# Expert results added into four planes by the scatter DMA

### Which function is being tuned?

```python
# after x = x + attention(layernorm(x)); h = layernorm(x): 2048 tokens x 256
shared = sigmoid(h @ shared_expert_gate_w.T) * ((silu(h @ shared_gate_w.T) * (h @ shared_up_w.T)) @ shared_down_w.T)
probs = softmax(h @ router_w.T)                      # 64 experts
top_vals, top_idx = lax.top_k(probs, 8)
top_vals = top_vals / sum(top_vals)
comb = zeros((T, E)).at[arange(T)[:, None], top_idx].add(top_vals)
for each expert e:                                   # gate_up: 256 -> 2 x 64, down: 64 -> 256
    g, u = split(h @ gate_up[e].T)
    expert_out += ((silu(g) * u) @ down[e].T) * comb[:, e]
return x + expert_out + shared
```

### What does the change do?

Each list row carries the token's unnormalised weights and its token number. An expert tile takes from a row the weight that belongs to the tile's expert (`share`; 0 for a filler row) and ScalarE multiplies by it when it copies the result out of PSUM. The scatter adds rows to the plane numbered tile mod 4, at the row of the token; filler rows go to 128 spare rows of the plane. Each scatter waits until the one four tiles before has landed. Four planes of 2,176 rows of 1 KB are cleared by SyncE's queue in steps 12 to 15 of routing. The last stage reads four rows of each token, adds them on VectorE, and multiplies by one factor for each token; TensorE and ScalarE's arithmetic are gone from it.

```diff
-ROW = C + 2 * TOPK
+ROW = C + 2 * TOPK + 1
+PLANES = 4
...
-    results = nc.dram_tensor("results", [N * TOPK, C], F32).ap()
+    results = nc.dram_tensor("results", [PLANES * (N + P), C], F32).ap()
...
+                if 12 <= s < 12 + PLANES:
+                    sp.dma_start(results[(s - 12) * (N + P):(s - 11) * (N + P), :].rearrange("(p n) c -> p n c", p=P),
+                                 filler[:, 0:C].rearrange("p (o c) -> p o c", o=1).broadcast_to([P, T + 1, C])
+                                 ).then_inc(cleared, 16)
...
+                if later(s, PLANES):
+                    w = (u - PLANES) % U
+                    pool.wait_ge(stored[w], (s - PLANES - w) * (16 // U) + 16)
+                    hold(pool, passed)
                 pool.indirect_dma_start(
                     out=results, out_offset=bass.IndirectOffsetOnAxis(ap=goes[u][:, 0:1], axis=0),
-                    in_=made[u][:, :], in_offset=None, bounds_check=N * TOPK - 1, oob_is_err=False
+                    in_=made[u][:, :], in_offset=None, compute_op=ALU.add
                 ).then_inc(stored[u], 16)
...
-                    sp.wait_ge(*dve_to.past(s - U, "sum"))
+                    sp.wait_ge(*dve_to.past(s - U, "goes"))
...
-                    nc.scalar.copy(made[v][:, :], ps_o[b][:, :]).then_inc(*act_o.up("o"))
+                    act.wait_ge(*dve_to.past(s - 4, "sum"))
+                    nc.scalar.activation(made[v][:, :], ps_o[b][:, :], ACT.Copy, scale=share[:, v:v + 1]).then_inc(*act_o.up("o"))
...
-                    dve.wait_ge(*dve_to.past(s, "sum"))
                     if later(s, U):
                         dve.wait_ge(stored[u], (s - u) * (16 // U))
-                    dve.tensor_scalar(goes[u][:, :], goes_f[:, u:u + 1], BIG, None, ALU.add
+                    dve.tensor_scalar(goes[u][:, :], rows[u][:, ROW - 1:ROW], float(u % PLANES * (N + P)), None, ALU.add
                                       ).then_inc(*dve_to.up("goes"))
...
-        by_tile = results.rearrange("(n p k) c -> n p k c", p=P, k=TOPK)
+        by_tile = results.rearrange("(k n p) c -> n p k c", p=P, k=PLANES)
...
+                sp.dma_start(got[u][:, :, :], by_tile[s]).then_inc(loaded[u], 16)
...
+                dve.tensor_tensor(pair[b][:, :, :], got[u][:, 0:2, :], got[u][:, 2:4, :], ALU.add
+                                  ).then_inc(*summed.up("pair"))
+                dve.wait_ge(*summed.past(s, "pair"))
+                dve.tensor_tensor(both[b][:, :], pair[b][:, 0, :], pair[b][:, 1, :], ALU.add
+                                  ).then_inc(*summed.up("both"))
+                dve.wait_ge(*summed.past(s, "both"))
+                dve.scalar_tensor_tensor(out=acc[:, s, :], in0=both[b][:, :], scalar=factor[:, s:s + 1],
+                                         in1=acc[:, s, :], op0=ALU.mult, op1=ALU.add).then_inc(*summed.up("out"))
```

More of the change, by code:

```diff
@@ L32 @@
 BEHIND = 4
-BIG = float(1 << 20)
 class Steps:
@@ L103, in moe_block @@
             ident=sb("ident", [P, P]),
-            weights=sb("weights", [P, T, TOPK]),
+            weights=sb("weights", [P, T, TOPK + 1]),
             esum=sb("esum", [P, T]),
@@ L109, in moe_block, with route @@
         )
-        route(nc, keep, lists, x_tiles, keys_in, vals_in, gate_up, down, shared_in, shared_down)
+        route(nc, keep, lists, results, x_tiles, keys_in, vals_in, gate_up, down, shared_in, shared_down)
         experts(nc, keep, lists, results)
         combine(nc, keep, results, out_tiles)
-def route(nc, k, lists, x_tiles, keys_in, vals_in, gate_up, down, shared_in, shared_down):
+def route(nc, k, lists, results, x_tiles, keys_in, vals_in, gate_up, down, shared_in, shared_down):
     acc, ident, weights, esum = k["acc"], k["ident"], k["weights"], k["esum"]
@@ L137, in route @@
         base_f = sb("base_f", [P, E])
-        dest = sb("dest", [P, T, TOPK])
         chosen = sb("chosen", [P, 2, E], BF16)
@@ L210, in route @@
         const_fill = sem("const_fill")
-        const_dest = sem("const_dest")
+        const_token = sem("const_token")
+        cleared = sem("cleared")
         const_table = sem("const_table")
@@ L303, in _ @@
                                  ).then_inc(filled, 16)
+                if 12 <= s < 12 + PLANES:
+                    sp.dma_start(results[(s - 12) * (N + P):(s - 11) * (N + P), :].rearrange("(p n) c -> p n c", p=P),
+                                 filler[:, 0:C].rearrange("p (o c) -> p o c", o=1).broadcast_to([P, T + 1, C])
+                                 ).then_inc(cleared, 16)
             sp.wait_ge(filled, 8 * 16)
+            sp.wait_ge(cleared, PLANES * 16)
             sp.wait_ge(gu_loaded, T * 16)
@@ L388, in _ @@
                     if e == 0:
-                        act.wait_ge(const_dest, 1)
-                    nc.scalar.copy(row[e % UR][:, C + TOPK:ROW], dest[:, e, :]).then_inc(*act_d.up("dest"))
+                        act.wait_ge(const_token, 1)
+                    act.wait_ge(*dve_c.past(e, "top"))
+                    nc.scalar.copy(row[e % UR][:, C + TOPK:ROW], weights[:, e, :]).then_inc(*act_d.up("dest"))
                 if d is not None:
@@ L579, in _ @@
                     dve.wait_ge(*act_e.past(e, "exp"))
-                    dve.max(weights[:, e, :], ex[:, :]).then_inc(*dve_c.up("top"))
+                    dve.max(weights[:, e, 0:TOPK], ex[:, :]).then_inc(*dve_c.up("top"))
                 if d is not None:
@@ L585, in _ @@
                     dve.wait_ge(*dve_c.past(e, "top"))
-                    dve.match_replace(marked[:, :], weights[:, e, :], ex[:, :], -1.0).then_inc(*dve_c.up("marked"))
+                    dve.match_replace(marked[:, :], weights[:, e, 0:TOPK], ex[:, :], -1.0).then_inc(*dve_c.up("marked"))
                 if d is not None:
@@ L590, in _ @@
                 if e is not None:
-                    dve.max_index(idx[:, :], weights[:, e, :], ex[:, :]).then_inc(*dve_c.up("index"))
+                    dve.max_index(idx[:, :], weights[:, e, 0:TOPK], ex[:, :]).then_inc(*dve_c.up("index"))
                 if b is not None:
@@ L727, in _ @@
             link(pool.memset(filler[:, :], 0.0))
-            pool.memset(filler[:, C:C + TOPK], -1.0).then_inc(const_fill, 1)
-            pool.iota(dest[:, :, :], [[P * TOPK, T], [1, TOPK]], base=-int(BIG), channel_multiplier=TOPK,
-                      allow_small_or_imprecise_dtypes=True).then_inc(const_dest, 1)
+            pool.memset(filler[:, C:C + TOPK], -1.0)
+            pool.iota(filler[:, ROW - 1:ROW], [[0, 1]], base=N, channel_multiplier=1,
+                      allow_small_or_imprecise_dtypes=True).then_inc(const_fill, 1)
+            pool.iota(weights[:, :, TOPK], [[P, T]], base=0, channel_multiplier=1,
+                      allow_small_or_imprecise_dtypes=True).then_inc(const_token, 1)
             pool.iota(steps16[:, :], [[P, T]], base=0, channel_multiplier=0, allow_small_or_imprecise_dtypes=True)
@@ L778, in experts @@
         junk = sb("junk", [P, U, TOPK])
-        goes_f = sb("goes_f", [P, U])
+        share = sb("share", [P, U])
         goes = [sb(f"goes{u}", [P, 1], I32) for u in range(U)]
@@ L915, in step @@
                         out=junk[:, u, :], in0=rows[u][:, C:C + TOPK], scalar=tile_exp_f[:, at(s)],
-                        in1=rows[u][:, C + TOPK:ROW], op0=ALU.is_equal, op1=ALU.mult,
-                        accum_out=goes_f[:, u:u + 1]).then_inc(*dve_to.up("sum"))
+                        in1=rows[u][:, C + TOPK:C + 2 * TOPK], op0=ALU.is_equal, op1=ALU.mult,
+                        accum_out=share[:, u:u + 1]).then_inc(*dve_to.up("sum"))
                 if live(s, 3, TILES):
@@ L941, in combine, with sb @@
 def combine(nc, k, results, out_tiles):
-    acc, weights, ident = k["acc"], k["weights"], k["ident"]
+    acc, weights = k["acc"], k["weights"]
     with ExitStack() as ctx:
+        def sb(name, shape):
+            return ctx.enter_context(nc.sbuf_tensor(f"combine_{name}", shape, F32))
         def sem(name):
@@ L947, in combine @@
         U = 4
[L948 to L957, removed]
+        got = [sb(f"got{u}", [P, PLANES, C]) for u in range(U)]
+        pair = [sb(f"pair{u}", [P, 2, C]) for u in range(2)]
+        both = [sb(f"both{u}", [P, C]) for u in range(2)]
+        probs = sb("probs", [P, T, TOPK])
+        factor = sb("factor", [P, T])
+        loaded = [sem(f"loaded{u}") for u in range(U)]
+        summed = Steps(sem("summed"), "pair", "both", "out")
+        divided = Steps(sem("divided"), "softmax", "probs", "total", "inverse", "factor")
         stored = sem("stored")
         block = ctx.enter_context(nc.Block())
-        by_tile = results.rearrange("(n p k) c -> n p k c", p=P, k=TOPK)
+        by_tile = results.rearrange("(k n p) c -> n p k c", p=P, k=PLANES)
         @block.sync
@@ L966, in _ @@
                 if s >= U:
[L967 to L971, removed]
+                    sp.wait_ge(*summed.past(s - U, "pair"))
+                sp.dma_start(got[u][:, :, :], by_tile[s]).then_inc(loaded[u], 16)
```

(26 more changed lines are left out.)

### What did one profiled run look like?

The page is one execution under the profiler, slowest core; times in us unless marked ns, Lnnn a source line. Parts: engine busy times, 40 slices in busy tenths (PEclk is TensorE's granted clock), DMA queues, the critical chain, the costliest instruction groups (busy, mean ns, idle before and its releaser), DMA issues. The chain is left out here.

```text
span 581.0 us, 15349 instructions
## 1 busy us (share of the span) xinstructions
PE 446.3 (77%) x2918; PEld 331.7 (57%) x2919; DVE 353.4 (61%) x1706; ACT 321.7 (55%) x986; POOL 319.9 (55%) x346
## 2 busy tenths in 40 slices
PE   3668898896989744219889999999989989805886
PEld 1334443453444322109878898888888988803665
DVE  3565576566476644516667777777777777703565
ACT  2345556555446443307667677777776767603553
POOL 4001577577467655724677777777777777740000
PEclk9898899899889966558899999999999999956999
DMA  9123689869656644426666766666666654108995
GB/s 281 71 92 99 215 279 342 272 226 307 199 177 210 214 145 149 139 82 194 177 186 176 210 189 204 183 190 194 186 191 188 192 161 114 39 0 285 377 415 225
DMA packets 72641, 112.93 MB, mean 194 GB/s; under 512 B 13002, under 2 KB 56218, under 8 KB 72608
## 3 DMA queue, kind: packets, MB, share of 16 engines
q1 hardware_dynamic: 53360, 74.21, 42.4%
q0 software_dynamic: 15360, 34.66, 16.3%
q10 hardware_dynamic: 3888, 3.67, 1.9%
HBM read 66.85 MB, written 54.00 MB: 208 GB/s over the span
## 5 line engine op out<-in xcount | busy, mean ns | idle before, releaser
L809 POOL DMA_INDIRECT results<-experts_made,experts_goes x192 | 187.4, 976 | 76.9 <-DVE experts_junk L914 33.8
L747 POOL DMA_INDIRECT lists<-route_row,route_pos x128 | 126.4, 987 | 118.1 <-DVE acc L637 48.8
L866 PE MATMUL experts_ps_gu<-w_gu,experts_rows_t 128*128 x768 | 126.0, 287 | 0.2
L866 PEld LDWEIGHTS experts_ps_gu<-w_gu,experts_rows_t 128*128 128x128 f32 x768 | 101.9, 193 | 5.6 <-issue 1.4
L888 ACT COPY experts_rows_t<-experts_ps_t 128x256 f32<-128x256 f32 x192 | 71.8, 374 | 40.2 <-PE experts_ps_t L858 40.1
L899 ACT COPY experts_made<-experts_ps_o 128x256 f32<-128x256 f32 x192 | 71.5, 372 | 26.7 <-PE experts_ps_o L876 18.1
L858 PE MATMUL experts_ps_t<-ident,experts_rows 128*128 128x128 f32 x384 | 75.3, 279 | 12.6 <-DMA experts_rows<-lists 12.6
L430 PE MATMUL route_ps_s<-route_keys,route_q_t 128*128 128x512 f32 x128 | 73.3, 702 | 10.8 <-issue 6.4
L875 PE MATMUL experts_ps_o<-w_dn,experts_hid_hi 128*128 x192 | 73.2, 381 | 7.4 <-DVE experts_hid_lo L920 6.4
L852 PE MATMUL experts_ps_h<-ident,experts_hid 128*128 128x128 f32 x192 | 53.5, 279 | 12.7 <-DVE experts_hid L926 7.8
L926 DVE TENSOR_TENSOR experts_hid<-experts_silu,experts_ps_gu 128x128 f32<-128x128 f32 x192 | 54.0, 281 | 12.9 <-ACT experts_silu L893 9.0
(11 more groups left out here) (136 smaller groups left out, 623.4 us busy)
## 6 DMA issues: line engine op xcount, KB each, us to landing
experts_rows<-lists SPq DMA_DIRECT2D x192, 136.0 KB
got<-results SPq DMA_DIRECT2D x32, 512.0 KB, 6.9
lists<-route_filler SPq DMA_DIRECT2D x8, 1088.0 KB
route_dn_in<-in_down SPq DMA_DIRECT2D x16, 512.0 KB, 4.1
w_gu<-in_gate_up SPq DMA_DIRECT2D x16, 512.0 KB
results<-experts_made,experts_goes POOLq DMA_INDIRECT x192
route_keys<-in_keys SPq DMA_DIRECT2D x64, 32.0 KB
route_vals<-in_vals SPq DMA_DIRECT2D x16, 128.0 KB, 2.3
```

The costliest lines, as they stand in the source:

```text
L747: pool.indirect_dma_start(out=lists, out_offset=bass.IndirectOffsetOnAxis(ap=pos[u][:, j:j + 1], axis=0), in_=row[u][:, :], in_offset=None ...
L809: pool.indirect_dma_start(out=results, out_offset=bass.IndirectOffsetOnAxis(ap=goes[u][:, 0:1], axis=0), in_=made[u][:, :], in_offset=None ...
L866: mm = pe.matmul(ps_gu[1 - b][:, :], rows_t[1 - b][:, c, :], w_gu_flat[:, bass.ds(e + c * P if c else e, P)], start=c == 0, stop=c == CH - 1)
```

### What were the times without the change?

| what | value |
|---|---|
| time, median of 3 runs | 578.55 us (575.85 to 584.29) |
| time of the profiled execution | 582.89 us |
| its span | 581.0 us |
| granted TensorE clock, mean | 0.912 |
| PE / PEld / DVE / ACT / POOL busy, share of the span | 77% / 57% / 61% / 55% / 55% |
| first scatter of results starts, last one starts | 267.76 us, 515.08 us |
| first load of the last stage starts | 524.74 us |

### Did it help?

New time over old: 1.184, so slower.

The changed kernel took 683.55 us, the median of five runs (683.12 to 687.2), against 578.50 us for the kernel before in the same measurement. The ratio is 1.184, with a 95% interval of 1.1807 to 1.1874: 18.4% slower. The profiled execution took 687.2 us, its span is 685.5 us against 581.0, and the mean granted clock of TensorE is 0.866 against 0.912.

What follows compares the result with a forecast made beforehand. The prediction took GpSimd's scatters to pace the experts' stage, unchanged, with the gain in the last stage: 578.5 - 20 + 4 = 562.5 us. It predicted 562 us, range 546 to 612.

Steps and rivals of the forecast that it cites:

- GpSimd paces the experts' stage, with 0.30 us before each scatter: Experts' stage: GpSimd's 192 scatters of 0.976 us start 1.28 us apart, 246 us in all; the other engines drain ahead.
- What the accumulate adds to one, no row shows; I take nothing.: Experts' stage: the price of accumulating in one GpSimd scatter, shown by no profile row, was taken as nothing.
- way to the other side: Experts' stage: accumulate descriptors cost GpSimd more or land late; 0.2 us more per scatter adds 38 us, 601 us; slower 0.36.
- The new wait, for the scatter four before to land, costs nothing: Experts' stage: landing takes about 2.3 us, four scatters leave 5.1 us; no cost unless accumulating more than doubles the landing.
- Dropping the bounds check wins nothing: Experts' stage: no gain per scatter, as routing's scatters without the check take 0.987 us.
- The DMA queues have room for a second read: Experts' stage: the DMA queues, 0.65 busy there, can take the accumulate's second read.
- The last stage falls from 56 us to 36: Last stage: 18.9 MB become 10.5 MB, 30 us at 346 GB/s; 36 us expected with first load, last store, shorter runs.
- The clears cost routing 4 us: Routing: clearing the planes writes 8.9 MB, 26 us at 346 GB/s, mostly hidden beside a share of 0.67; 4 us taken.

### Why was the prediction wrong?

The main cause of the slowdown is the add itself. It makes GpSimd's scatter instruction 1.54 us long in place of 0.96 to 0.98, 192 times over, in a stage that GpSimd paces. The stage from the first to the last scatter grew by 105.8 us, and the whole span of the profiled runs by 104.5 us; what the last stage saved and what routing lost cancel each other (22.2 and 21.4 us). With the add alone taken out of the changed kernel a scatter took 0.959 us, the stage 247.2 us as before (247.3), and the kernel 575.98 us in one run, against 683.55.

- **GpSimd paces the experts' stage, with 0.30 us before each scatter.** Right: 1.54 + 0.30 us is the step of the changed kernel, 83 us busy in 100.
- **"What the accumulate adds to one, no row shows; I take nothing."** This is the step that failed. The add cost 0.57 us a scatter; with 192 of them, 109 us. Taking an unknown price as zero was worst just here, on the engine that had no slack. The prediction's own way to the other side named the right engine and a dearer scatter, at 0.2 us more and 601 us: a third of the size. The upper end of its range, 612 us, lay only 11 us above that.
- **What the 1.54 us are.** They don't go by bytes: with half of each row added, the instruction took 1,542 ns all the same, while the DMA engines fell from 0.96 to 0.70 busy. They don't come from queueing either: the first scatter, with none in front, took 1.60 us. An adding scatter makes 144 packets where a plain one makes 48, because each row is a packet of its own instead of four rows in one. That the larger number is what takes the time fits, but was not tried by itself. The Trainium skill (Perfetto Trace Analysis, section "DMA Instruction — SWDGE (GPSIMD)") says that such an instruction's row ends when GpSimd's last processor has written its descriptors, not when the data has moved; the traces agree, for the data of a 1.54 us instruction lands 3.8 us after its start, and fewer bytes leave the row as long. The same skill's page DMA: Bandwidth & Descriptors (section "Anatomy of one DMA — SWDGE (gpsimd) path") calls the generation of descriptors a small and variable cost; here the instruction that does it takes 1.54 us and paces half of the kernel, and the measurement decides.
- **The new wait, for the scatter four before to land, costs nothing.** Right: landing grew from about 2.3 to 3.8 us, and four scatters at the new pace leave 7.4. With the add taken out the kernel kept this wait and ran at the old pace.
- **Dropping the bounds check wins nothing.** Nearly right: a plain scatter without it took 0.959 us against 0.976, 3.3 us in 192.
- **The DMA queues have room for a second read.** Wrong in size, though it did not set the pace. With a plain scatter the engines are busy 0.69 x 100 / 78 = 0.88 us a tile, with the add 0.96 x 100 / 55 = 1.75 us. The profile's count of bytes read from device memory, 58.56 MB, is the same with and without the add, so no second read shows there; what shows is the time. An estimate from this, if a tile takes the engines as long at a faster pace: even with an instruction as short as before, the stage would not have gone below 192 x 1.75 = 336 us. A second wall seems to stand right behind the first.
- **The last stage falls from 56 us to 36.** Right: 34.0 us, 22.2 us saved, at 322 GB/s; with the plain scatter it was 34.5.
- **The clears cost routing 4 us.** The size was off, as far as is known: the stretch in which they run got 7 to 9 us longer, which is put down to them by where they stand, for no kernel without them was timed. And a term was missing. The list row became 4 bytes longer, 1,092 bytes, and that slowed the DMA engines while routing writes filler rows into its lists: in one 48 us window of routing, in which nothing else differs in the transfers, the engines went from 273 GB/s at 0.85 busy to 231 at 0.96. Padding the row to 1,152 bytes brought 288 GB/s at 0.86, and 668.35 us in place of 683.55. Together the two made routing 21.4 us longer in the profiled run, and 14.8 and 16.3 us in the profiles of two other kernels with the same routing (the one with a plain scatter and one that adds only half of each row). The runs show the price of this length and not its mechanism.

Summed up for routing, the experts' stage, the step between it and the last stage, and the last stage: 21.4 + 105.8 - 0.5 - 22.2 is the 104.5 us by which the span grew. The prediction had 4 + 0 + 0 - 20.

### What carries over to other kernels?

Before an operation is given more to do on the engine that paces a stage, find its price, and where no row has it, time the operation by itself before the rest is built around it; here 0.57 us a scatter outweighed a saving of 22 us nearly five times over. Look also at what a change does to the length of rows that move by DMA: one extra float made them 1,092 bytes, and padding them to 1,152, with more bytes, gave back some 15 us. Before adding by DMA, look for room on the engine that issues it and on the DMA engines, since here it took more of each: 1.54 us in place of 0.96, and 1.75 us a tile in place of 0.88.

### What did the runs show of the hardware that was not expected?

- An adding scatter of 128 rows takes GpSimd 1.54 us against 0.96 for a plain one, with rows of 512 or of 1,024 bytes alike (1,542 ns each).
- It makes 144 packets against 48, one for each row where a plain scatter puts four rows into one, and doubles the DMA engines' time for a tile, load included, from 0.88 to 1.75 us; with half the bytes it is 0.70 x 100 / 55 = 1.27 us. From its start to the landing it took 3.8 us against about 2.3.
- In one 48 us window of routing the DMA engines moved 231 to 242 GB/s with list rows of 1,092 bytes, 273 with 1,088 and 288 with 1,152. A filler row of 1,092 bytes took on average 70 to 72 ns on its engine, one of the other two lengths 52; once the filler rows were written, the packets of the list scatters took 181 to 189 ns with all three.
